# Attention and a gated expert layer on one core: batches written out without an engine loop, and score banks in one rotation over all heads

### Which function is being tuned?

```python
# cross attention; decoded = layernorm(x), encoded = ctx; 16 heads of 16 features
q = decoded @ Wq.T + bq ; k = encoded @ Wk.T + bk ; v = encoded @ Wv.T + bv
attn = softmax(einsum('bhqd,bhkd->bhqk', q, k))
z = einsum('bhqk,bhkd->bhqd', attn, v).reshape(B, Sq, D)
x = x + layernorm(z + decoded) * gamma + beta
# 8 dense experts, each gated by a logit that is kept only above a threshold
y_in = layernorm(x)
logits = y_in @ gate_weight.T
mask = logits >= sort(logits.reshape(-1))[4 * 256 * 6 - 1]
h = gelu(y_in @ w1.T + b1)            # per expert, 1024 wide
out = x + sum over experts of (h @ w2.T + b2) * (logits * mask)
```

### Which lines change?

The loop over batches 4 to 13 is gone: each batch is written out, with its number as a constant in the program. The bank of a head is its number over all batches modulo 3, so every head takes the bank of the head three before it. The empty semaphore increments (`alone`) that stood behind waits on SyncE, GpSimd and ScalarE are gone. Sizes, data types and the order of work on each engine stay.

```diff
-    SCORE_BANK = (0, 1, 2, 0, 1, 2, 0, 1, 2, 0, 1, 2, 0, 1, 2, 1)
-    SCORE_AGO = tuple(next(d for d in range(1, HEADS) if SCORE_BANK[k - d] == SCORE_BANK[k]) for k in range(HEADS))
+    SCORE_BANKS = 3
+
+    def score_bank(b, h, j):
+        return scores[head(b, h, j) % SCORE_BANKS]
...
-    def over_batches(eng, body):
-
-
-        def end(b):
+    def over_batches(body):
+
+        for b in range(FIRST, LAST + 1):
             body(b, lambda k: 0 <= b + k < B)
-
-        for b in range(FIRST, 4):
-            end(b)
-        with eng.Fori(4, B - 2) as b:
-            body(b, lambda k: True)
-        for b in range(B - 2, LAST + 1):
-            end(b)
...
             wait(sp, qk_lo_ready, 2 * n + h + 1)
-            alone(sp, sp_passed)
             wait(sp, s_full, head(n - 1, h, UH))
...
-            dve.tensor_reduce(neg_max[:, k, :], scores[SCORE_BANK[k]], AX_X, ALU.max, negate=True).then_inc(max_done, 1)
+            dve.tensor_reduce(neg_max[:, k, :], score_bank(*at), AX_X, ALU.max, negate=True).then_inc(max_done, 1)
...
-            k = UH * h + j
             if j == 0:
                 wait(pe, stacked[h], 16 * STACK_DMAS * (b + 1))
-            wait(pe, exp_done, head(b, h, j) - SCORE_AGO[k] + 1)
+            wait(pe, exp_done, head(b, h, j) - SCORE_BANKS + 1)
```

More of the change, by code:

```diff
@@ L65, in sem @@
         return ctx.enter_context(nc.semaphore(name))
-    sp_passed, pool_passed, act_passed, dve_passed = sem("attention_sp_passed"), sem("attention_pool_passed"), sem("attention_act_passed"), sem("attention_dve_passed")
     w_hi = {n: sb(f"w{n}_hi", [P, KC, D], F32R) for n in "qkv"}
@@ L250, in body @@
                 load_z(b, 0)
-        over_batches(sp, body)
+        over_batches(body)
         sp.wait_ge(pv_full, 4 * B)
@@ L277, in after @@
                 pool.wait_ge(root_done, first + k)
-                alone(pool, pool_passed)
             pool.tensor_tensor(spread[:, norms], stats[:, norms, :, 1], stats[:, norms, :, 4], ALU.subtract).then_inc(root_done, 1)
@@ L358, in body @@
                 wait(pool, v_full, n + 1)
-                alone(pool, pool_passed)
                 pool.tensor_copy(ctx_hi[:], ctx_raw[:]).then_inc(ctx_hi_done, 1)
                 wait(pool, ctx_hi_done, n2 + 1)
-                alone(pool, pool_passed)
                 pool.tensor_tensor(ctx_lo[:], ctx_raw[:], ctx_hi[:].bitcast(F32), ALU.subtract).then_inc(ctx_ready, 1)
-        over_batches(pool, body)
+        over_batches(body)
     @block.scalar
@@ L382, in exp @@
                 k = UH * h + j
-                last = act.activation(probs[j % PROBS][:, c, :], scores[SCORE_BANK[k]][:, c, :], ACT.Exp, bias=neg_max[:, k, c:c + 1])
+                last = act.activation(probs[j % PROBS][:, c, :], score_bank(b, h, j)[:, c, :], ACT.Exp, bias=neg_max[:, k, c:c + 1])
             last.then_inc(exp_done, 1)
@@ L411, in residual @@
             wait(act, v_ready, cap(p + 2, B))
-            alone(act, act_passed)
             for i in range(TB):
@@ L461, in body @@
                 wait(act, x2T_full, p2 + 1)
-                alone(act, act_passed)
                 act.activation(x2T_hi[:, :, col(p2 * S, S)], turn, ACT.Copy).then_inc(x2T_hi_ready, 1)
-        over_batches(act, body)
+        over_batches(body)
     @block.vector
@@ L575, in body @@
                 dve.tensor_tensor(x2T_lo[:, :, batch], turn, x2T_hi[:, :, batch].bitcast(F32), ALU.subtract).then_inc(x2T_lo_ready, 1)
-        over_batches(dve, body)
+        over_batches(body)
     @block.tensor
@@ L616, in score @@
         def score(b, h, j):
-            k = UH * h + j
             if j == 0:
                 wait(pe, stacked[h], 16 * STACK_DMAS * (b + 1))
-            wait(pe, exp_done, head(b, h, j) - SCORE_AGO[k] + 1)
+            wait(pe, exp_done, head(b, h, j) - SCORE_BANKS + 1)
             for c in range(TB):
-                last = pe.matmul(scores[SCORE_BANK[k]][:, c, :], qk_stk[h][:, j, 0, c * P:(c + 1) * P], qk_stk[h][:, j, 1, :], start=True, stop=True)
+                last = pe.matmul(score_bank(b, h, j)[:, c, :], qk_stk[h][:, j, 0, c * P:(c + 1) * P], qk_stk[h][:, j, 1, :], start=True, stop=True)
             last.then_inc(s_full, 1)
@@ L709, in body @@
                         attend(b, h, 0)
-        over_batches(pe, body)
+        over_batches(body)
 def experts(nc, ctx, io, keep):
```

### Where does the old version spend its time?

The page is one execution under the profiler, slowest core; times in us unless marked ns, Lnnn a source line. Parts: engine busy times, 40 slices in busy tenths (PEclk is TensorE's granted clock), DMA queues, the critical chain, the costliest instruction groups (busy, mean ns, idle before and its releaser), DMA issues.

```text
span 1963.2 us, 37196 instructions
## 1 busy us (share of the span) xinstructions
PE 1855.1 (94%) x12939; PEld 1650.9 (84%) x12939; DVE 1151.7 (59%) x2280; ACT 689.3 (35%) x1301; POOL 391.3 (20%) x683
## 2 busy tenths in 40 slices
PE   3999988995799999999999999999999999999998
PEld 3777777774688899999999999999999999999997
DVE  4999999995676654444444454444444444444444
ACT  2777777774322222222222222222222222222222
POOL 4456556555000301101100110011011001100000
PEclk9999999997899999999999999999999999999999
DMA  4676767763000100000010001001000100000000
GB/s 86 90 104 95 104 94 94 99 86 74 4 1 1 59 29 0 26 18 2 0 43 1 0 0 44 1 0 43 1 1 0 43 1 1 0 1 12 21 21 33
DMA packets 75833, 65.26 MB, mean 33 GB/s; under 512 B 38138, under 2 KB 67172, under 8 KB 73700
## 3 DMA queue, kind: packets, MB, share of 16 engines
q1 hardware_dynamic: 75748, 64.13, 18.2%
HBM read 30.46 MB, written 8.39 MB: 20 GB/s over the span
## 4 chain that ended last, share of the span: by engine, by line
PE 72%; DVE 1%; ACT 0%; issue 0%; DVEq 0%; ACTq 0%
PE psum L1036 36%; PE psum L1023 36%; DVE stage L979 0%; DVE h_lo L927 0%; ACT h_raw L859 0%; PE psum L1063 0%; DVE h_hi L925 0%; PE psum L1083 0%; DVE x L935 0%; DVE w_lo L899 0%; ACT w_hi L851 0%; PE psum L1073 0%; DVE bit L973 0%; DVE x L1001 0%; DVE tried L975 0%
## 5 line engine op out<-in xcount | busy, mean ns | idle before, releaser
L859 ACT ACTIVATE h_raw<-psum,b 128x512 f32<-128x512 f32 x512 | 351.8, 687 | 1085.9 <-PE psum L1023 1085.9
L925 DVE CAST h_hi<-h_raw 128x512 fp32r<-128x512 f32 x512 | 223.1, 436 | 692.0 <-ACT h_raw L859 688.9
L1036 PE MATMUL psum<-w_hi,h_hi 128*128 128x256 f32 x2048 | 575.7, 281 | 1.9 <-DVE h_lo L927 1.9
L1036 PE MATMUL psum<-w_hi,h_lo 128*128 128x256 f32 x2048 | 575.0, 281 | 0.0
L1036 PE MATMUL psum<-w_lo,h_hi 128*128 128x256 f32 x2048 | 574.6, 281 | 0.0
L1023 PE MATMUL psum<-x2T_hi,w_hi 128*128 (+1 forms) x1024 | 409.4, 400 | 4.9 <-DVE w_lo L899 4.9
L1036 PEld LDWEIGHTS psum<-w_lo,h_hi 128*128 128x128 f32 x2048 | 390.7, 191 | 19.0
L1036 PEld LDWEIGHTS psum<-w_hi,h_hi 128*128 128x128 f32 x2048 | 384.4, 188 | 26.0 <-DVE h_lo L927 3.9
L1023 PE MATMUL psum<-x2T_lo,w_hi 128*128 (+1 forms) x1024 | 405.2, 396 | 0.0
L1023 PE MATMUL psum<-x2T_hi,w_lo 128*128 (+1 forms) x1024 | 399.0, 390 | 0.0
L1036 PEld LDWEIGHTS psum<-w_hi,h_lo 128*128 128x128 f32 x2048 | 384.4, 188 | 0.0
(11 more groups left out here) (159 smaller groups left out, 1476.8 us busy)
## 6 DMA issues: line engine op xcount, KB each, us to landing
qk_stk<-qk_hi SPq DMA_DIRECT2D x32, 256.0 KB, 4.7
qk_stk<-qk_hi SPq DMA_DIRECT2D x64, 128.0 KB, 5.8
qk_stk<-qk_lo SPq DMA_DIRECT2D x64, 128.0 KB, 6.1
stage<-in_w1T SPq DMA_DIRECT2D x8, 1024.0 KB, 5.0
stage<-in_w2T SPq DMA_DIRECT2D x8, 1024.0 KB, 7.0
x<-in_x SPq DMA_DIRECT2D x16, 256.0 KB, 2.7
ctx_raw<-in_ctxT SPq DMA_DIRECT2D x16, 256.0 KB, 3.4
z_rows<-z SPq DMA_DIRECT2D x32, 128.0 KB, 3.2
```

The costliest lines, as they stand in the source:

```text
L859: act.activation(h_raw[j % 2][:], h_bank[j % HB], ACT.Gelu_apprx_tanh, bias=b1_now[s][:, j:j + 1]).then_inc(gelu_done, 1)
L925: dve.tensor_copy(h_hi[j % HN][:], h_raw[j % 2][:]).then_inc(h_hi_done, 1)
L1036: last = pe.matmul(y_bank[y][:, c, :], a[j % HN][:, tok], m[s][:, j, :], start=(j == 0 and i == 0 and c % 2 == 0), stop=(j == JC - 1 and i ...
```

### How fast was the old version?

| what | value |
|---|---|
| median of 3 runs | 1965.42 us (1964.4 to 1966.37) |
| profiled execution | 1965.03 us, span 1963.2 us |
| TensorE (PE) busy | 1855.1 us, 94% |
| TensorE weight load (PEld) busy | 1650.9 us, 84% |
| VectorE (DVE) busy | 1151.7 us, 59% |
| ScalarE (ACT) busy | 689.3 us, 35% |
| GpSimd (POOL) busy | 391.3 us, 20% |

### What was predicted before the run?

VectorE was taken to bound attention; 0.62 us times 16 batches, 10 us, less about 2 us partly returning, gave 8 us less and 1957.5 us, range 1949 to 1965, with nothing from writing out batches or missing increments.

### Faster or slower?

Faster: a run takes 0.54% less time than it did.

The changed kernel takes 1956.17 us (median of 5 runs, 1952.72 to 1957.0) against 1965.42 us before (5 runs, 1964.4 to 1966.37). The medians differ by 9.25 us; the ratio of their runs is 0.9946, with a 95% interval of 0.9935 to 0.9957. The profiled execution is the fastest of the five, with 1952.72 us and a span of 1950.9 us, so its trace shows somewhat more than the typical gain.

A forecast was written before the change was run, and what follows sets the result against it.

The forecast's parts named there:

- VectorE sets the pace in attention: Attention, first 460 us: VectorE sets the pace; its 43 waits for transposes total 22.4 us, so hardly more can come back.
- These waits go: Attention: TensorE's score waits for an exponential, 26.2 us in 29 waits, two a batch, vanish with a strict bank rotation.
- VectorE's 0.62 us: End of each batch: VectorE's wait for late transposes goes, 0.62 us times 16 batches, 10 us.
- 2 us taken off because a wait partly returns: VectorE in attention: a removed wait partly returns at the next one, so 10 us becomes 8 us less.
- Nothing from writing the batches out, nothing from the missing increments: Attention: loop ends cost VectorE nothing that shows, and the increments stand on engines with slack; both worth nothing.
- Code as the strongest danger: Ten batches of new instructions to fetch: if VectorE or TensorE lost 1.5 us in each batch, about 1972 us.

### Why was the prediction right, and where its steps missed?

The forecast was 1957.5 us, 8 us less than before, all of it from the new order of the score banks; measured were 1956.17 us, 9.25 us less. The direction and the sum were right. Of the steps, the first held; the one on the banks named the right place but had too large a size (8 us, of which the runs show 3.5 to 4.7 us), and the one that gave the rest of the change nothing was wrong. That the two errors nearly cancel is luck.

The main cause of the measured gain, the largest single one in the rows, is the strict rotation of the three score banks. The old table gave two heads of a batch a bank that had been used only two heads before (a short reuse), just where VectorE has no finished work in stock. With the batches written out, putting the old table back alone moves the period of a batch (from one end of a batch on VectorE to the next) from 26.59 to 26.99 us, 0.40 us, which is 4.7 us over the twelve periods from the first to the thirteenth end of a batch. With an engine loop kept, the rotation gives the same 26.6 us in batches where the loop doesn't jump. The second cause is the missing increments: with only them put back, the trace is 1.2 us longer ahead of the first end of a batch, 0.3 us in the middle and 1.7 us in the last two batches, the median is 2.6 us higher, and the gain against the kernel before beside it is 1.5 us smaller. How large each share is in the median time is less certain than in the rows, since runs of one kernel differ by 1.6 to 6.2 us: the written-out kernel with the old table took 1960.62 us against 1966.38 us beside it, so by the medians 5.8 us of gain need no rotation and 3.5 us are left for it, while its rows give it at least 4.7 us. That the rotation is the largest part rests on the rows; the medians alone don't order the parts.

**VectorE sets the pace in attention.** Right. The prediction said that VectorE sets the pace, so that only what reaches it counts (it reckoned with 26 us a batch where 27.06 us were measured; nothing hangs on it). TensorE's standstills, of which the longest took 1.67 us in each batch, were worth only that: the whole gain of a period stands at one of VectorE's waits, 0.35 us, and at the instruction behind it, 0.11 us. The kernel with as many short reuses of a bank as before, but placed on heads 4 and 6, shows the same from the other side: a period of 26.64 us and 1954.77 us, with a score that still stands still in each batch.

**"These waits go", and VectorE's 0.62 us with them.** The prediction had TensorE's two waits for an exponential vanish, and VectorE's 0.62 us at the end of a batch with them, 10 us over 16 batches. This step was over-sized. The score's waits went, but TensorE's standstill moved to the very next work: the transposes of head 13 need the same exponential, which ScalarE delivers late, behind a layer norm of 1.09 us. A standstill of 1.67 us became one of 1.37 us. What TensorE gained was about the time of the one score that it now does ahead of the wait: its standstill is 0.30 us shorter. VectorE's wait shrank from 0.62 to 0.27 us; with the second held-back score, the period lost 0.46 us, of which 0.40 us are the rotation's, instead of 0.62 us. The wrong sentence is the one that TensorE stood still for "an exponential that its next transposes don't need yet": the transposes that come right behind the held score are those of head 13, and it is exactly their exponential that the score waited for.

**2 us taken off because a wait partly returns.** The prediction took 2 of its 10 us off on the ground that a wait removed partly returns at the next one. Another of VectorE's waits did grow, from 0.64 to about 0.74 us, but shorter gaps just ahead of it shrank by as much, and nothing came back in a period. The deduction compensated by luck for a part of the step before.

**Nothing from writing the batches out, nothing from the missing increments.** The prediction put both at nothing. Wrong, by about 3 us in the rows and up to 5.8 us in the medians. It was read from the middle of attention and from rows that end at 460 us, where it nearly holds: loop and increments cost 0.07 us per period. But attention goes on to the last end of a batch at 497 us. In the last batches VectorE has no work in stock, and the chains of small dependent steps set the time. An empty increment costs GpSimd 0.10 us between two dependent steps. With only the increments put back, the last two batches took 28.8 instead of 27.1 us, and the kernel 1958.77 instead of 1956.17 us. What the loop alone cost was not tried in a run of its own. The rows leave little for it: of the 5.4 us gained in the twelve periods the rotation makes 4.7 us and the increments 0.3 us, so 0.4 us are left, and in the kernel before the last batch written out ahead of the loop took 27.01 us where the batches in the loop took 27.06 us. A loop of three batches a turn, with the rotation and the increments, took 1971.31 us, and 1958.7 us if the 12.6 us of its two jumps are taken off, as much as the same kernel written out (1958.77 us). By the medians about 4 us would be left for the loop (9.25 less 3.5 and 1.5 us), which no row shows. It can't have a part in the 1.7 us gained ahead of the first end of a batch, since it begins only after that; of these 1.7 us the increments explain 1.2 us, and the other 0.5 us stay open.

**Code as the strongest danger.** The prediction named the fetching of ten more batches of instructions as the strongest way to a slower kernel. It didn't come for straight code: 1.52 MB of instructions arrived instead of 1.13 MB, and the running batches keep their period of 26.59 us. A jump can be dear: a loop whose turn holds three batches left TensorE's weight loads for 5.07 and 5.01 us, and ScalarE for 4.36 and 4.30 us, without an instruction at its two jumps back, over 6 us per jump, and made the kernel slower than before (1971.31 against 1966.38 us), though it had the rotation. The loop before, of one batch a turn, had no such gap: its periods all lie between 27.03 and 27.07 us. The Trainium skill, page "Runtime: NRT & Kernel Launch", section on instruction fetch mechanics, says that straight code is fetched ahead by the sequencer, mostly hidden, and that a taken branch whose target lies outside the window held near it stalls until the target is fetched. The traces fit both: no such gap in the running batches when they are written out, and gaps of 5.07 and 5.01 us at the jumps of the long loop. The instruction queues q8 and q14 speak for fetches: from 165 to 420 us they brought nothing in the kernel with one batch a turn, and 0.23 MB in the one with three; and near the end of each gap of the latter a packet of q14 started (at 227.9 and 313.9 us), just ahead of the restart of TensorE's weight loads at 228.26 and 314.54 us. For which engine a packet was, no row shows, so that the gaps are fetches stays likely and not shown.

**The granted clock at the end of attention.** The profiled run of the kernel before had a granted clock of 0.76 from 460 to 465 us, right behind a standstill of 2.28 us of TensorE; the profiled run of the changed kernel stayed at 1.00 until 463 us, and the time from its 13th to its 14th end of a batch was 23.2 instead of 25.8 us. The kernels with the old table, or with the increments, show 0.50 to 0.67 in an answering stretch and 25.05 to 26.46 us; the written-out kernel with the short reuses on heads 4 and 6 stayed at 0.99 or above until 463 us and took 22.39 us. The changed kernel's profiled run was also its fastest, 3.5 us below its median, so a part of the 3.9 us behind the 13th end of a batch may be missing in its typical run. Whether a clock that falls in some runs makes the spread of 1952.7 to 1957.0 us wasn't tried.

### What carries over to other kernels?

When a wait is taken away, look at what the same engine does next and what that needs: if it needs the same event, the wait only moves, and the gain is the work that now fits ahead of it. A short reuse of a buffer costs where its consumer has no work in stock, so where the number of buffers doesn't divide the number of uses in a turn of the loop, putting the short reuses where the stock is deep (here heads 4 and 6) serves as well as a strict rotation. Read the cost of bookkeeping (an increment, a loop) in the stretch where short dependent chains set the time, at the start and the end, not in the busy middle; and before a loop body is made three times as long, compare the gap at its jump with the gain.

### What did the runs show of the hardware that wasn't expected?

- An empty semaphore increment on GpSimd adds 0.10 us between two dependent instructions (0.38 against 0.28 us from start to start).
- A jump back in a loop of three batches a turn, written in the same way on five engines, left TensorE's weight loads idle for 5.07 and 5.01 us and ScalarE for 4.36 and 4.30 us; after the first jump about 4 us with a granted clock of 0.50 followed. A loop of one batch a turn showed no such gap.
- From 165 to 420 us the instruction queues brought nothing for the loop of one batch a turn, 0.23 MB for the loop of three, and 0.40 MB for the batches written out.
- The middle of attention repeats within 0.04 us per batch in nearly all periods, so differences of 0.05 us per batch can be read from one trace, while whole runs of the same kernel differ by 1.6 to 6.2 us.
